# Feed-forward weights handled by halves of a ring slot instead of whole slots

**Profiler page.** The page is one execution under the profiler, slowest core; times in us unless marked ns, Lnnn a source line. Parts: engine busy times, 40 slices in busy tenths (PEclk is TensorE's granted clock), DMA queues, the critical chain, the costliest instruction groups (busy, mean ns, idle before and its releaser), DMA issues.

```text
span 3719.1 us, 49181 instructions; the slowest of 8 cores (3696.6 to 3719.1 us)
## 1 busy us (share of the span) xinstructions
PE 3456.9 (93%) x15904; PEld 1564.1 (42%) x15904; DVE 2862.5 (77%) x3350; ACT 2216.2 (60%) x2633; POOL 313.6 (8%) x583
## 2 busy tenths in 40 slices
PE   6999999959999998889999998899999999999995
PEld 3444444424444343334444443344444444444442
DVE  5899999979999998889999988799999632111113
ACT  3688787868888865468888654688875321111010
POOL 1000000000000001210000012100000120000000
PEclk9999999979999999999999999999999999999997
DMA  9799999999888889898787988988789887555562
GB/s 172 162 223 216 220 220 208 211 258 203 188 192 201 186 194 234 246 247 206 186 206 193 238 240 255 249 224 216 208 244 255 243 261 224 175 171 176 181 204 82
DMA packets 176830, 782.81 MB, mean 210 GB/s; under 512 B 20288, under 2 KB 28480, under 8 KB 110528
## 3 DMA queue, kind: packets, MB, share of 16 engines
q0 software_dynamic: 70640, 328.24, 47.1%
q1 hardware_dynamic: 56016, 283.64, 22.9%
q10 hardware_dynamic: 49920, 167.79, 12.5%
HBM read 814.19 MB, written 201.33 MB: 273 GB/s over the span
## 4 chain that ended last, share of the span: by engine, by line
PE 35%; DVE 25%; DMA 17%; issue 15%; ACT 4%; ACTq 1%; POOL 1%; DVEq 1%; another core or an unknown queue 0%; POOLq 0%; SPq 0%
DVE abw L1287 12%; PE psF L798 10%; PE psF L704 7%; PE psF L782 7%; PE psF L772 6%; DMA r2f<-x2r 6%; DVE ya_t L1307 4%; DMA ring<-wq 3%; PE psN L704 2%; PE psR L704 2%; DMA dbc<-nrm 2%; DVE ya_t L1314 1%; ACT ring L874 1%; DMA out<-nrm 1%; DVE xp_t L1250 1%
## 5 line engine op out<-in xcount | busy, mean ns | idle before, releaser
L1287 DVE TENSOR_TENSOR_SCAN abw<-abw,cpk_t,wp 128x1026 f32<-128x1026 f32 x384 | 901.3, 2347 | 24.7 <-ACT wp L916 15.5
L772 PE MATMUL psF<-x1n,ring 128*128 128x512 bf16 x3728 | 861.6, 385 | 60.6 <-DVE th L1444 18.8
L798 PE MATMUL psF<-h_t,ring 128*128 128x512 bf16 x4096 | 895.0, 382 | 21.1 <-ACT ring L874 13.2
L782 PE MATMUL psF<-x1n,ring 128*128 128x512 bf16 x3728 | 846.5, 380 | 48.3 <-DVE h_t L1458 41.2
L874 ACT ACTIVATE ring<-ring,cv_t 128x4096 bf16<-128x4096 bf16 x192 | 710.4, 3700 | 205.7 <-DMA ring<-wq 204.5
L798 PEld LDWEIGHTS psF<-h_t,ring 128*128 128x128 bf16 x4096 | 402.6, 98 | 515.1 <-issue 39.0
L772 PEld LDWEIGHTS psF<-x1n,ring 128*128 128x128 bf16 x3728 | 367.3, 99 | 522.5 <-issue 100.8
L782 PEld LDWEIGHTS psF<-x1n,ring 128*128 128x128 bf16 x3728 | 362.1, 98 | 502.8 <-issue 77.4
L1250 DVE TENSOR_TENSOR_SCAN xp_t<-ab_t,w 128x768 f32<-128x768 f32 x256 | 447.5, 1748 | 11.8 <-ACT ab_t L891 11.6
L704 PE MATMUL psF<-u_bf,wst 128*128 128x512 bf16 (+1 forms) x2160 | 441.6, 365 | 5.1 <-DVE dt L1188 4.5
L1458 DVE SCALAR_TENSOR_TENSOR h_t<-psF,cpk_t,th 128x512 bf16<-128x512 f32 x132 | 98.5, 747 | 302.3 <-PE psF L782 299.5
(11 more groups left out here) (170 smaller groups left out, 2556.9 us busy)
## 6 DMA issues: line engine op xcount, KB each, us to landing
ring<-wc SPq DMA_DIRECT2D x228, 1024.0 KB, 7.4
ring<-wq POOLq DMA_DIRECT2D x192, 1024.0 KB, 12.3
wc<-ring ACTq DMA_DIRECT2D x96, 1024.0 KB, 11.3
dtc<-dbc ACTq DMA_DIRECT2D x48, 512.0 KB, 12.4
wst<-wmix POOLq DMA_DIRECT2D x45, 512.0 KB, 11.4
dbc<-stg SPq DMA_DIRECT2D x84, 256.0 KB, 18.6
rsp<-r_t ACTq DMA_DIRECT2D x64, 256.0 KB, 8.9
x2r<-x1f POOLq DMA_DIRECT2D x64, 256.0 KB, 6.8
```

Source lines behind the costliest of these rows:

```text
L772: mm = te.matmul(bG[:], gate_w(NP + q, 0, k), x1n3[:, k, :], start=(k == 0), stop=(k == EC - 1))
L782: mm = te.matmul(bU[:], gate_w(NP + q, 1, k), x1n3[:, k, :], start=(k == 0), stop=(k == EC - 1))
L798: mm = te.matmul(psF[hc % 4][:], down_w(NP + q, k), h3[:, kk, :], start=(kk == 0), stop=(kk == IC - 1))
L1287: ve.tensor_tensor_scan(out=abp[:, P % 4, :], data0=abp[:, P % 4, :], data1=wp3[:, ec % 2, :], initial=crr3[:, ec * NM + m, 0:1], op0=ALU. ...
```

**Timings so far.**

| what | value |
|---|---|
| time, median of 3 runs | 3744.67 us (3732.07 to 4027.28) |
| profiled execution | 3720.69 us, span 3719.1 us |
| TensorE busy | 3456.9 us, 93% |
| VectorE busy | 2862.5 us, 77% |
| ScalarE busy | 2216.2 us, 60%, of it the conversions at L874 710.4 us |
| GpSimd busy | 313.6 us, 8%, of it the weight loads at L486 103.1 us |
| DMA packets | 176830, 782.81 MB |
| GpSimd's weight load, issue to landing | 12.3 us median, 1024 KB |
| SyncE's weight load, issue to landing | 7.4 us median, 1024 KB |

**Task.**

```python
def step(x, inp):                       # 16 states for each of 2048 channels
    u_s, dt_s, b_s, c_s = inp           # dt = softplus(u@Wdt+bdt)+1e-4, b = u@Wb+bb, c = u@Wc+bc
    Abar = jnp.exp(dt_s[:, :, None] * A)
    Bbar = dt_s[:, :, None] * (b_s[:, :, None] * B_base)
    x = Abar * x + Bbar * u_s[:, :, None]
    y = jnp.sum(c_s[:, :, None] * C_base * x, axis=-1) + D * u_s
    return (x, y)

def _dequant(wq, scale):                # wq int32 in 0..255; gate, up [8192,2048], down [2048,8192]
    return (wq.astype(jnp.float32) - 128.0) * scale[:, None]
g = jnp.einsum('bsh,ih->bsi', hidden_state, Wg)
u = jnp.einsum('bsh,ih->bsi', hidden_state, Wu)
h = jax.nn.silu(g) * u
ffn = jnp.einsum('bsi,hi->bsh', h, Wd)

x = _layernorm(x + ssm(x)); x = _layernorm(x + ffn(x))
```

**Patch.** Each slot gets two halves of 2048 columns with semaphores of their own: gate and up of a block, or the first and the last 16 of the 32 row groups of a down block. Each half is loaded by a transfer of its own and converted by an activation of its own. The first half of a slot is reloaded once the gate (or the first 16 matmuls of the down block) of its old block is done, counted on `s_g`, and the second once the whole old block is done. TensorE waits for a half just ahead of its use. In ScalarE's order slot q held the conversion of block q + 2 ahead of the decay pairs; now it holds the second half of block q + 1 there, and behind the decay pairs the store of block q + 1 and the first half of block q + 2. GpSimd now issues, at block s, the second half of block s + 4 and the first half of block s + 5. The store of a converted block stays whole.

```diff
--- before.py
+++ after.py
@@ -64,7 +64,12 @@
     return z < NP or (z - NP) // NU == store_pass((z - NP) % NU)
 
 
-CONVS = [z for z in range(NP + NT * NU) if is_conv(z)]
+
+
+SUBS = [(z, j) for z in range(NP + 3) for j in (0, 1)]
+for _q in range(1, NT * NU):
+    SUBS += [(NP + q, j) for q, j in ((_q + 1, 1), (_q + 2, 0)) if 3 <= q < NT * NU]
+SUBS = [(z, j) for z, j in SUBS if is_conv(z)]
 
 
 def by_silu(t, ic):
@@ -81,9 +86,9 @@
     return TANH.index((t, ic)) + 1
 
 
-def conv_n(z):
-
-    return CONVS.index(z) + 1
+def sub_n(z, j):
+
+    return SUBS.index((z, j)) + 1
 
 
 def stored_n(z):
@@ -245,6 +250,11 @@
         sq2 = th3[:, 1, :]
         x2r3 = x2r[:].rearrange("p (m s) -> p m s", m=4)
 
+        def half(z, j):
+
+            o = (z % R) * 4096 + j * 2048
+            return ring[:, o:o + 2048]
+
         def gate_w(z, j, k):
             o = (z % R) * 4096 + j * 2048 + k * 128
             return ring[:, o:o + 128]
@@ -280,8 +290,8 @@
         s_wp = sem("s_wp")
         s_c0, s_bst, s_cst = sem("s_c0"), sem("s_bst"), sem("s_cst")
         s_stg = [sem(f"s_stg{i}") for i in range(SG)]
-        s_cl = [sem(f"s_cl{i}") for i in range(R)]
-        s_ld = [sem(f"s_ld{i}") for i in range(R)]
+        s_cl = [sem(f"s_cl{i}") for i in range(2 * R)]
+        s_ld = [sem(f"s_ld{i}") for i in range(2 * R)]
         s_st = [sem(f"s_st{i}") for i in range(R)]
         s_sub = sem("s_sub")
         s_dtc = [sem(f"s_dtc{i}") for i in range(2)]
@@ -448,17 +458,18 @@
                     z, u = NP + q, q % NU
                     if is_stored(z - R):
                         sy.wait_ge(s_st[z % R], stored_n(z - R))
-                    if z - R >= NP:
-                        sy.wait_ge(s_pe, q - R + 1)
                     if u not in FLY and q < NU:
                         e = EARLY.index(u)
                         sy.wait_ge(s_st[e % R], stored_n(e))
                     elif q // NU == store_pass(u) + 1:
                         e = NP + store_pass(u) * NU + u
                         sy.wait_ge(s_st[e % R], stored_n(e))
-                    sy.dma_start(out=ring3[:, z % R, :],
-                                 in_=wc[u * 128:(u + 1) * 128, :]
-                                 ).then_inc(s_ld[z % R], 16)
+                    for j in (0, 1):
+                        if z - R >= NP:
+                            sy.wait_ge(s_g if j == 0 else s_pe, q - R + 1)
+                        sy.dma_start(out=half(z, j),
+                                     in_=wc[u * 128:(u + 1) * 128, j * 2048:(j + 1) * 2048]
+                                     ).then_inc(s_ld[2 * (z % R) + j], 16)
 
                 for q in range(NT * NU):
                     if not is_conv(NP + q):
@@ -476,16 +487,17 @@
                 gp.memset(cv_t[:, 2:3], E_MIN)
                 gp.memset(cv_t[:, 3:4], EPS).then_inc(s_cv, 1)
 
-                def load_conv(z):
+                def load_conv(z, j):
+
                     u = EARLY[z] if z < NP else (z - NP) % NU
                     if z >= R:
                         if is_stored(z - R):
                             gp.wait_ge(s_st[z % R], stored_n(z - R))
                         if z - R >= NP:
-                            gp.wait_ge(s_pe, z - R - NP + 1)
-                    gp.dma_start(out=ring3[:, z % R, :],
-                                 in_=wq[u * 128:(u + 1) * 128, :]
-                                 ).then_inc(s_cl[z % R], 16)
+                            gp.wait_ge(s_g if j == 0 else s_pe, z - R - NP + 1)
+                    gp.dma_start(out=half(z, j),
+                                 in_=wq[u * 128:(u + 1) * 128, j * 2048:(j + 1) * 2048]
+                                 ).then_inc(s_cl[2 * (z % R) + j], 16)
 
                 def load_wst(y):
                     ec, j = divmod(y, 3)
@@ -520,11 +532,15 @@
                     while z < NP * (y - 6) // (3 * EC - 6):
                         if z == 3:
                             gp.wait_ge(s_prj, chunk_n(1, NCH - 1))
-                        load_conv(z)
+                        load_conv(z, 0)
+                        load_conv(z, 1)
                         z += 1
                 for q in range(4):
                     if q in FLY:
-                        load_conv(NP + q)
+                        load_conv(NP + q, 0)
+                        load_conv(NP + q, 1)
+                if 4 in FLY:
+                    load_conv(NP + 4, 0)
 
 
                 for g in range(4):
@@ -622,8 +638,11 @@
 
                 for t in range(NT):
                     for s in range(NU):
-                        if t * NU + s + 4 < NT * NU and is_conv(NP + t * NU + s + 4):
-                            load_conv(NP + t * NU + s + 4)
+                        z = NP + t * NU + s + 4
+                        if z < NP + NT * NU and is_conv(z):
+                            load_conv(z, 1)
+                        if z + 1 < NP + NT * NU and is_conv(z + 1):
+                            load_conv(z + 1, 0)
                         if t > 0 and s == LN2_AT - 1:
                             for hc in range(NS):
                                 load_r2(t - 1, hc)
@@ -725,19 +744,20 @@
                     te.matmul(psR[:], ones_t[:], acc2q[:],
                               start=True, stop=True).then_inc(s_stat2, 1)
 
-                def unit_ready(q):
+                def unit_ready(q, j):
                     z = NP + q
                     if is_conv(z):
-                        te.wait_ge(s_sub, conv_n(z))
+                        te.wait_ge(s_sub, sub_n(z, j))
                     else:
-                        te.wait_ge(s_ld[z % R], load_n(z))
+                        te.wait_ge(s_ld[2 * (z % R) + j], load_n(z))
 
                 stat1(0)
 
                 te.wait_ge(s_bst, 3 * EC)
                 te.wait_ge(s_cst, 3 * EC)
                 for q in range(3):
-                    unit_ready(q)
+                    unit_ready(q, 0)
+                    unit_ready(q, 1)
                 for k in range(EC):
                     te.wait_ge(s_x1c, k + 1)
                     for s in range(3):
@@ -795,6 +816,9 @@
                                 kk = half * 32 + k
                                 if hc == 0 and kk == IC - 1:
                                     te.wait_ge(s_h, (t + 1) * IC)
+                                if k == 16:
+                                    mm.then_inc(s_g, 1)
+                                    unit_ready(q, 1)
                                 mm = te.matmul(psF[hc % 4][:], down_w(NP + q, k),
                                                h3[:, kk, :],
                                                start=(kk == 0), stop=(kk == IC - 1))
@@ -869,15 +893,15 @@
                                   func=AF.Identity, bias=bc_v[:, ec:ec + 1]
                                   ).then_inc(s_c0, 1)
 
-                def subtract(z):
-                    se.wait_ge(s_cl[z % R], cast_n(z))
-                    se.activation(out=ring3[:, z % R, :], in_=ring3[:, z % R, :],
+                def subtract(z, j):
+                    se.wait_ge(s_cl[2 * (z % R) + j], cast_n(z))
+                    se.activation(out=half(z, j), in_=half(z, j),
                                   func=AF.Identity, bias=cv_t[:, 0:1]).then_inc(s_sub, 1)
 
                 def store_unit(z):
 
                     u = EARLY[z] if z < NP else (z - NP) % NU
-                    se.wait_ge(s_sub, conv_n(z))
+                    se.wait_ge(s_sub, sub_n(z, 1))
                     se.dma_start(out=wc[u * 128:(u + 1) * 128, :],
                                  in_=ring3[:, z % R, :]).then_inc(s_st[z % R], 16)
 
@@ -1051,7 +1075,8 @@
                                 copy_c0(ec + 1)
                             if n in (0, 4, 10, 14):
                                 if z < NP * (4 * ec - 7 + (n > 0) + (n > 4) + (n > 10)) // (4 * EC - 8):
-                                    subtract(z)
+                                    subtract(z, 0)
+                                    subtract(z, 1)
                                     z += 1
                             elif n in (2, 7, 11) and stored < z:
                                 store_unit(stored)
@@ -1059,14 +1084,16 @@
                         if n == 6 and ec > 0:
                             square_r(0, ec - 1)
                 while z < NP:
-                    subtract(z)
+                    subtract(z, 0)
+                    subtract(z, 1)
                     z += 1
                 while stored < NP:
                     store_unit(stored)
                     stored += 1
                 for q in range(3):
                     if q in FLY:
-                        subtract(NP + q)
+                        subtract(NP + q, 0)
+                        subtract(NP + q, 1)
                 se.wait_ge(s_prj, EC * NCH)
                 for i in range(SG):
                     last = max(m for m in range(9 * EC) if m % SG == i)
@@ -1085,7 +1112,7 @@
 
                 def gate(t, ic):
```

(12 more changed lines are left out.)

**Outcome.** Slower: a run takes 1.4% more time than it did.

The changed kernel took 3797.97 us in the middle run (3758.08 at least), the kernel before 3744.67. The ratio is 1.0136, 95% interval 1.0075 to 1.0197: some 50 us slower, where 13 us faster was forecast and 3768 us was the upper end of the range. Some executions take several per cent longer with the cores of a die at a lower clock; the middle times count them in, the ratios leave them out.

The account below looks back on a forecast made before the run. TensorE was taken to set the pace, the gain bounded by its 30.6 us of waits for converted weights. 3744.7 - 15 + 5 + 3 = 3738 us, put at 3732; range 3700 to 3768.

Parts of the forecast that it names:

- What bounds the kernel: Early first feed-forward pass: TensorE sets the pace, busy 191 of 200 us; VectorE, 197 of 200, equally full and untouched.
- About 15 us back from TensorE's waits for converted weights: Gate and down blocks: half of TensorE's 30.6 us of waits (17.4 and 13.2) returns, as first halves are ready sooner.
- ScalarE holds up the decays by 1.9 us in place of 3.7: ScalarE, conversions ahead of decays: each half converted by itself delays them about 1.9 us at a time instead of 3.7.
- 5 us for the fixed part of 192 more conversions: ScalarE, 60% busy: 0.26 us fixed per conversion adds 50 us of work, of which perhaps a tenth shows.
- 3 us for about 54,000 more packets: DMA engines, 0.86 to 0.88 busy: rows half as long mean more packets, an estimated 3 us of later landings.
- The last 6 us, from 3738 to 3732: Whole kernel: sum of 3738 lowered to 3732, as the earlier kernel's profiled run took 3720.7, below its middle time.
- The way to the other side: ScalarE: a slot's second conversion behind decay pairs (220.5 us waiting) makes first halves late; TensorE waits more, clock falls: 3775 us.

**Why the prediction was wrong.**

The main cause: behind the decay pairs (ScalarE's exponentials for the scans, each pair of which first waits until VectorE has freed a buffer), ScalarE comes to the conversion only after waiting for VectorE, and the 2 us conversion then stands directly in front of the next gate activation (the tanh or silu of a block's gate product, which VectorE and then TensorE need). The gate is late, VectorE and TensorE wait for it, and in the passes beside the scans VectorE has hardly any slack, so the waits add to the time. Putting the conversion of a first half just behind the next gate instead gave 0.9986 of the time before (0.9948 to 1.0023), with everything halved and TensorE's waits for converted weights nearly as long (59 to 73 us by core, 58 to 74 with the change); moving whole conversions behind the decay pairs in the unhalved kernel gave 1.0153 (1.0114 to 1.0191).

One instance in the changed kernel, second pass, core 3 (timeline: start, duration, engine, line, operation):

```profile
1975.74 3.40 PE L803 MATMUL psF<-x1n,ring 128*128 128x512 bf16 x15
...
1976.76 2.00 ACT L898 ACTIVATE ring<-ring,cv_t 128x2048 bf16<-128x2048 bf16 x1 [1.21 <-issue]
...
1978.78 1.28 ACT L1125 ACT_TABLE_LOAD   x1
1980.07 0.69 ACT L1125 ACTIVATE th<-psF,cpk_t 128x512 f32<-128x512 f32 x1
1980.66 1.99 ACT L898 ACTIVATE ring<-ring,cv_t 128x2048 bf16<-128x2048 bf16 x1
...
1980.90 3.61 PE L792 MATMUL psF<-x1n,ring 128*128 128x512 bf16 x16 [1.77 <-ACT th L1125]
...
1985.28 0.67 ACT L1121 ACTIVATE th<-psF,der_t 128x512 f32<-128x512 f32 x1
...
1986.06 0.69 DVE L1473 SCALAR_TENSOR_TENSOR th<-th,psF 128x512 f32<-128x512 f32 x1 [3.07 <-ACT th L1121]
```

The up matmuls were already running, so the gate's input was complete when the conversion began at 1976.76. The gate ran only at 1980.07, after 2.00 us of conversion and its table load. TensorE stood 1.77 us for it, not for weights. ScalarE was now behind, its next decays began at 1982.55, the next gate at 1985.28, and VectorE stood 3.07 us.

The same in sum, in the second pass, blocks 12 to 64, on core 5. First the kernel before, then the changed one (waits: total us, times, longest; the last line: stretch and its length, busy us of TensorE, weight loads, VectorE, ScalarE and GpSimd, then granted clock, DMA share, GB/s):

```profile
ACT abw L906 <- DVE ya_t L1314: 22.1, 31, 1.6
...
DVE th L1444 <- ACT th L1094: 4.7, 6, 1.3
...
1663.00:2049.70 386.70, 364.37 (x1665) 161.40 (x1666) 376.15 (x450) 317.64 (x379) 18.62 (x35) 1.00 0.83 198
```

```profile
ACT abw L930 <- DVE ya_t L1343: 55.9, 25, 4.6
...
DVE th L1473 <- ACT th L1121: 16.7, 10, 2.9
PE psF L792 <- ACT th L1125: 8.8, 8, 1.6
...
1664.90:2067.70 402.80, 366.68 (x1665) 161.25 (x1664) 379.09 (x453) 319.60 (x404) 34.25 (x65) 0.99 0.84 196
```

The stretch grew by 16.1 us. TensorE, VectorE and ScalarE did the same work within 3 us, the clock was 0.99 to 1.00, and the waits list none of TensorE for a conversion in either. What is new is VectorE's idle time, 10.6 us before (386.70 - 376.15) and 23.7 us now (402.80 - 379.09), and 12.0 us of that growth is the wait for the tanh (4.7 to 16.7). VectorE was 97% busy here before, so hardly a wait of it fails to show. With the first half's conversion behind the gate the stretch took 379.7 us.

Blocks 12 to 64 of the first three passes together, core 5 (us):

| kernel | length | VectorE idle | of it for the tanh |
|---|---|---|---|
| before | 1169.4 | 32.9 | 5.2 |
| the change | 1197.0 | 63.6 | 37.6 |
| its store and first half ahead of the decay pairs | 1169.4 | 35.3 | 6.2 |
| before, whole conversions behind the decay pairs | 1221.9 | 86.0 | 58.8 |
| the change, conversions a block earlier | 1190.3 | 54.7 | 23.3 |
| the change, first half just behind the next gate | 1151.3 | 24.4 | 0 |

Where the kernel lost time, it lost about what VectorE waited for the tanh.

Over the whole span too, the time goes with VectorE's wait for the tanh and not with the other two (us, each on its slowest core; by core the wait for the tanh is 31 to 38 us before, 71 to 75 with the change and 34 in the last row):

| kernel | ratio to before | VectorE for the tanh | TensorE for conversions | GpSimd for stores |
|---|---|---|---|---|
| before | 1 | 37.5 | 34.3 | 146.9 |
| the change | 1.0136 | 71.4 | 73.6 | 305.0 |
| its store and first half ahead of the decay pairs | 1.0012 | 35.9 | 44.8 | 279.5 |
| its loads and waits, ScalarE's order of before | 1.0004 | 29.5 | 19.5 | 161.9 |
| before, whole conversions behind the decay pairs | 1.0153 | 96.7 | 82.6 | 242.6 |
| the change, only its store ahead | 1.0158 | 80.2 | 68.1 | 184.3 |
| the change, conversions a block earlier | not settled, slower in its two shortest runs | 61.2 | 13.3 | 325.1 |
| the change, first half just behind the next gate | 0.9986 | 34.2 | 67.0 | 261.4 |

The Trainium skill, "Perfetto Trace Analysis", section "Identifying Performance Opportunities" (its part "Optimization Strategy"), advises to look for the gaps of the most contended engine within the regime of interest, as that engine can change over time. The trace agrees: over the span TensorE is busiest (93%), but beside the scans the growth of VectorE's gaps from 10.6 to 23.7 us in the stretch above decided.

Point by point:

- *What bounds the kernel* was half right, and here lies the main miss. The prediction named TensorE as the pace and VectorE as just as full, but then took VectorE as untouched by the change and gave its waits no term in the sum. Its work doesn't change, but its waits do: 37.5 to 71.4 us for the tanh.
- *About 15 us back from TensorE's waits for converted weights*: this step failed, twice. The waits grew from 34.3 to 73.6 us (the prediction counted 30.6 of the 34.3). And they don't set the time: with 67.0 us of them no loss showed (first half just behind the next gate), and with 13.3 us of them there was no gain (conversions a block earlier).
- *ScalarE holds up the decays by 1.9 us in place of 3.7*: it looked at what the conversion delays behind it in the same block, and not at what the moved one delays in the next, the gate. ScalarE waited 307.6 us for VectorE at the decay pairs (220.5 before), with work for the next block queued behind that wait.
- *5 us for the fixed part of 192 more conversions*: the size of the fixed part was right. A half takes 1.990 us, so two cost 0.28 us more than one of 3.700 us, and the conversions took 48.5 us more over the span (50 forecast). The Trainium skill, "ScalarE: Activation LUTs", section "What ACT_TABLE_LOAD costs", has the same split, about 280 ns and 0.833 ns per column with a pointer bias, about 1990 ns at 2048 columns. The trace agrees. With all halving kept and ScalarE's order of before the ratio was 1.0004 (0.9969 to 1.0038): neither this cost nor the gain hoped for shows.
- *3 us for about 54,000 more packets*: 60,493 more came, and halves landed in 10.1 us against 12.3 for whole blocks. No run shows a cost.
- *The last 6 us, from 3738 to 3732*, had no mechanism: they were taken off because the profiled run of the kernel before was shorter than its middle time.
- *The way to the other side* was named, at 3775 us: the second conversion of a slot stands behind the decay pairs. It put the damage on late weights and a falling clock. The place was right, the mechanism wrong: the clock stayed at 0.99 to 1.00 in the stretch above, and weights weren't what was waited for. It should have had the sum, since the diff shows the move and the trace showed 220.5 us of ScalarE waiting at exactly that spot.

What stays open: why converting a block earlier took most of the gate's delay away in the second and third pass and not in the first. On core 5 VectorE waited 7.5 and 2.0 us for the tanh in blocks 12 to 64 of those passes (16.7 and 11.1 with the change), but 13.8 us in the first (9.8 with the change). Weights that come sooner are not the reason in these stretches, since with the change the waits list none of TensorE for a conversion there. What late weights cost in the down blocks (27.2 us of waits with the change, 13.2 before) was not measured apart.

**What to carry to other kernels.**

When work moves within one engine's in-order program, ask what it now stands behind and what it now stands in front of: a wait that was idle time becomes the wait of everything queued after it. Put work that has time in hand (here conversions) directly behind the instruction that others wait for, not between a wait and that instruction. Judge a split apart from the reordering that comes with it: here the split alone changed nothing that the runs can resolve (1.0004, 0.9969 to 1.0038), and the reordering alone cost 1.5% (1.0153, 1.0114 to 1.0191).

**What the runs showed of the hardware beyond that.**

One die started slowly in the profiled run of the changed kernel. On core 3 the granted clock was 0.81 from 60 to 150 us and 0.90 from 150 to 300 us, with TensorE busy 88.36 of 90 and all of 150 us, and cores 0 to 2 showed 0.80 to 0.82 and 0.90; on core 5 it was 0.96 and 1.00. First core 3, then core 5:

```profile
60.00:150.00 90.00, 88.36 (x352) 38.36 (x353) 67.31 (x77) 43.35 (x58) 3.73 (x7) 0.81 0.80 152
150.00:300.00 150.00, 150.00 (x676) 69.64 (x675) 134.72 (x153) 108.24 (x125) 13.28 (x25) 0.90 0.81 180
```

```profile
60.00:150.00 90.00, 86.96 (x406) 40.36 (x407) 77.02 (x89) 50.83 (x68) 3.73 (x7) 0.96 0.81 155
150.00:300.00 150.00, 150.00 (x744) 72.70 (x743) 148.52 (x172) 122.59 (x141) 16.47 (x31) 1.00 0.96 215
```

Core 3 ran 676 matmuls in the second stretch and core 5 744 of the same program. Core 3 started its last projection matmul at 785.2 us, core 5 at 759.3. This isn't the change's doing: with the change's loads and waits but ScalarE's order of before, cores 4 and 5 of the profiled run started in the same way, while cores 6 and 7 of that die stood at 0.96 and 0.97. Core 4 of that run:

```profile
60.00:150.00 90.00, 88.10 (x350) 38.19 (x351) 66.99 (x77) 43.34 (x58) 3.73 (x7) 0.80 0.81 152
```

The runs don't show what set it off. The Trainium skill, "TensorE: Matmul & The Clock Gate", section "Part 1: The HAM clock gate", tells of a peak-current limiter that takes a whole die to 13/16 of its clock, 0.81, when three of its cores run dense matmuls. The 0.81 of core 3 agrees with that level, but the condition alone didn't bring it about here: all eight cores ran the same matmuls, four cores of one die fell in one profiled run, two of one die in another, and in the other six none did. The slow start accounts for part of the distance between 3758 us, the fastest run of the change, and its 3798.
